# Masked attention of a small transformer layer: features 32 columns a head, turned together, products in four row tiles

## What was changed

Features stand in 32 columns a head, 24 of them used, so that a turn's queries and keys are turned by four transposes into one bank. The high part is made from that bank by ScalarE, the low part by VectorE, and the product of a head is three products of 24 rows (high with high, high with low, low with high) for each half of the keys, two heads interleaved. Both sums go to the two halves of one bank and are copied by one instruction of VectorE. Scores and products take banks 2, 3 and 7. ScalarE copies the turned queries and the outputs, VectorE no more. The half squares of the log features get their own 8 columns a bank in place of being summed into the 192. The order of the lead and of the turns is new. In the experts' part the high part of the rows is made by GpSimd and the low part by VectorE, before by ScalarE and GpSimd. The diff, cut to its core, with the removed lines of longer functions left out, since they stand in the kernel above:

```diff
-        FQ = view(bigw, 8192, [P, RT, H, 3 * M])
-        FK = [view(bigw, 12800, [P, 2, H, 3 * M]), view(kw_, 4736, [P, 2, H, 3 * M])]
+        fq = [view(bigw, 8192 + 1024 * b, [P, 2, H, 32]) for b in range(B)]
+        fk = [view(bigw, 10240 + 1024 * b, [P, 2, H, 32]) for b in range(B)]
...
-        PG = view(kw_, 0, [P, 2, GH * L])
+        PG = view(kw_, 0, [P, GH, L + P])
...
-        FQT = sb("FQT", [P, GH, L], F32R, over="Vg", off=4 * 1024)
-        FKT = sb("FKT", [P, GH, L], F32R, over="Vg", off=4 * 2048)
+        FH = sb("FH", [P, 2, L], F32R, over="Vg", off=4 * 1024)
+        FL = sb("FL", [P, 2, L], F32R, over="Vg", off=4 * 1536)
+        OTb = view(ptw, 2560, [P, 2 * L])
...
         def logs_out_act(act, b, side):
             for q in range(2):
                 act.wait_ge(s_logs, 4 * b + 2 * side + q + 1)
-                o = (fk if side == 0 else fq)[b][:, q]
-                act.activation(o, log_bank(b, side, q).rearrange("p (h m) -> p h m", m=M), ACT.Copy).then_inc(s_logs_read, 1)
+                act.activation((fk if side == 0 else fq)[b][:, q, :, 0:M], log_bank(b, side, q), ACT.Copy)
+                act.activation(halfsq[side][:, 2 * b + q, :], half_squares(b, side, q), ACT.Copy).then_inc(s_logs_read, 1)
...
+            logs_out_act(act, 0, 0)
+            copy_T(act, "K", 0)
+            features_exp(act, 0, 1)
+            high_act(act, 2, False, 3)
+            features_exp(act, 0, 0)
+            high_act(act, 3, False, 4)
             for side in range(2):
+                rows_out_act(act, 1, side)
+            copy_T(act, "Q", 1)
+            copy_T(act, "K", 1)
             for side in range(2):
                 logs_out_act(act, 1, side)
...
+            f = fq[b][:, q, :, 0:M]
+            if b == 0:
+                dve.wait_ge(s_logs, 2 + q + 1)
+                src, h = log_bank(0, 1, q), half_squares(0, 1, q)
+            else:
+                dve.wait_ge(s_logs_read, 4 + q + 1)
+                src, h = f, halfsq[1][:, R, :]
+            link_dve(dve.tensor_reduce(qmx[:, R, :], src, AX.X, ALU.max))
+            dve.tensor_tensor(qls[:, R, :], qmx[:, R, :], h, ALU.subtract)
+            dve.tensor_tensor(f, src, qmx[:, R, :].unsqueeze(2).broadcast_to([P, H, M]),
                               ALU.subtract).then_inc(s_less_q, 1)
...
+                bank = ps[:, LOG_BANKS[b][side][q], :]
                 for k in range(KT):
-                    o = log_bank(b, side, q)[:, 8 * M * k:8 * M * k + 8 * M]
-                    pe.matmul(o, xT[:, side, k, at], projb, start=True, stop=False)
-                    mm = pe.matmul(o, x2T[:, side, k, at], halfb, start=False, stop=True)
+                    pe.matmul(bank[:, 8 * M * k:8 * M * k + 8 * M], xT[:, side, k, at], projb, start=True, stop=True)
+                    mm = pe.matmul(bank[:, H * M + 8 * k:H * M + 8 * k + 8], x2T[:, side, k, at], halfb, start=True, stop=True)
                 mm.then_inc(s_logs, 1)
...
-            SGB = (2, 3) if masked else (2, 3, 7)
+            SGB = [(2, 3, 7)[n % 3] for n in range(len(sg))]
+            if masked:
+                SGB[0:4] = (2, 3, 2, 3)
+                SGB[4:] = [(7, 2, 3)[n % 3] for n in range(len(sg) - 4)]
...
+                    def features_T(g):
                         b, hg = divmod(g, 4)
+                        if hg == 0:
+                            pe.wait_ge(s_feat_exp, 2 * b + 2)
+                        o = bank_T("F", g)
+                        for side, f in enumerate((fq, fk)):
                             for q in range(2):
+                                mm = pe.transpose(o[:, L * side + P * q:L * side + P * q + P],
+                                                  f[b][:, q, 4 * hg:4 * hg + 4, :].rearrange("p h m -> p (h m)"), identf[:, :])
                         mm.then_inc(ts["a_t"], 1)
...
+                    def features(g, pair):
+                        units = [(j, sg_bank(("G", g, j))) for j in pair]
+                        if pair[0] == 0:
+                            pe.wait_ge(*read(use_no["F", g]))
+                        for n, (x, y) in enumerate(((FH, FH), (FH, FL), (FL, FH))):
+                            for k in range(2):
+                                for j, o in units:
+                                    rows = slice(32 * j, 32 * j + M)
+                                    mm = pe.matmul(o[:, L * k:L * k + L - P * k], x[rows, 1, P * k:P * k + P],
+                                                   y[rows, 0, P * k:L], start=(n == 0 and k == 0), stop=(n == 2),
+                                                   skip_group_check=True)
+                                    if n == 2 and k == 1:
+                                        mm.then_inc(ts["a_s"], 1)
+                    def sums(g, k):
+                        pe.wait_ge(*after("a_exp", 2 * g + k + 1))
+                        if masked and k == 0:
+                            pe.wait_ge(*after("a_sr", sg_no["G", g, GH - 1] + 1))
                         if k == 0 and g >= 1:
+                            pe.wait_ge(*after("a_acc", g))
                         b, hg = divmod(g, 4)
                         for j in range(GH):
                             h = 4 * hg + j if masked else hg
+                            at = L * head_at(j)
+                            v = V2[:, 2 * b + k, VW * h:VW * h + 32]
+                            mm = pe.matmul(ps[32 * j:32 * j + 32, 6, 0:L], v, PTn[:, k, at:at + L],
+                                           start=(k == 0), stop=(k == 1), skip_group_check=True)
+                        for j in range(GH if masked else 0):
+                            h = 4 * hg + j
+                            v = V2[:, 2 * b + k, VW * h:VW * h + 32]
+                            mm = pe.matmul(ps[32 * j:32 * j + 32, 6, L + P * k:2 * L], v, PG[:, j, L * k:L * k + L - P * k],
+                                           start=False, stop=(k == 1), skip_group_check=True)
+                        mm.then_inc(ts["a_pv"], 1)
...
                         logs_pe(pe, 0, 1)
+                        qkv_pe(pe, 3)
                         pe.wait_ge(s_logs_read, 2)
                         rows_T("Q", 0)
                         rows_T("K", 0)
-                        qkv_pe(pe, 3)
+                        key_max_T("KM", 0)
                         scores_q(0, 0)
-                        key_max_T("KM", 0)
+                        key_max_T("KB", 0)
                         qk_T_pe(pe, 1)
-                        key_max_T("KB", 0)
                         scores_q(0, 1)
+                        rows_T("Q", 1)
+                        rows_T("K", 1)
...
                         if has_i:
                             scores_q(i, 0)
                         if has_g:
+                            features_T(g)
                             rows_T("QT", g)
                         if has_i:
                             scores_q(i, 1)
                         if has_g:
                             scores_k(g, 0)
+                            features(g, (0, 1))
                         if i + 1 < NG:
                             rows_T("Q", i + 1)
+                        if has_o:
+                            sums_T(o)
+                        if has_g:
+                            features(g, (2, 3))
+                            scores_k(g, 1)
+                        if i + 1 < NG:
                             rows_T("K", i + 1)
+                        if i in (1, 2):
+                            key_max_T(("KM", "KB")[i - 1], 1)
                         if has_g:
+                            sums(g, 0)
+                            sums(g, 1)
...
+                def sums_out(eng, g):
+                    eng.wait_ge(*after("a_pv", 2 * g + 2))
+                    if g >= 1:
+                        eng.wait_ge(*read(use_no["O", g - 1]))
+                    if masked:
+                        eng.tensor_copy(OTb, ps[:, 6, :]).then_inc(ts["a_acc"], 1)
...
+                    def features_high(g):
+                        n = use_no["F", g]
+                        act.wait_ge(*after("a_t", n + 1))
+                        act.activation(FH.rearrange("p a n -> p (a n)"), bank(n), ACT.Identity,
+                                       bias=small_eps).then_inc(ts["a_fh"], 1)
                     if masked:
                         lead_act(act, copy_T)
+                        for i in range(1, NG + 2):
+                            g, o = i - 1, i - 2
+                            has_g = 0 <= g < NG
+                            if has_g:
+                                features_high(g)
+                                copy_T(act, "QT", g)
+                                exps(g, 0)
+                            if i + 1 < NG:
+                                copy_T(act, "Q", i + 1)
+                            if o >= 0:
+                                outputs(act, o)
+                            if has_g:
+                                exps(g, 1)
```

(163 more changed lines are left out.)

247 lines of the change are left out of this document (39 added, 208 removed).

## What the kernel has to compute

```python
def _L0_attn_ref(x, Wqkv_w, Wqkv_b, proj, out_w, out_b):
    B, L, D_MODEL = (2, 256, 256); H = 16; DH = 16; M = 24; WINDOW = 128
    def _sb_features(x, proj, is_query):
        xh = x * math.sqrt(SCALE)
        x_dash = jnp.einsum('bhld,md->bhlm', xh, proj)
        diag = 0.5 * jnp.sum(xh * xh, axis=-1, keepdims=True)
        log_feat = x_dash - diag
        stab = max of log_feat over m (queries) or over l and m (keys)
        return (jnp.exp(log_feat - stab) + EPS, stab)
    ...
    global_out_cumsum = jnp.einsum('bhnm,bhnm->bhn', q_prime, jnp.cumsum(k_prime, axis=-2))
    kv = jnp.cumsum(k_prime[..., :, :, None] * v[..., :, None, :], axis=-3)
    global_out = jnp.einsum('bhlm,bhlmd->bhld', q_prime, kv)
    g_scores = jnp.einsum('bhmd,bhnd->bhmn', q_prime, k_prime) * SCALE + mask
    global_qk = jnp.where(g_scores <= 0, 0.0, g_scores)
    l_scores = jnp.einsum('bhmd,bhnd->bhmn', q, k) * SCALE + mask
    QK_lse = logsumexp(l_scores, axis=-1, keepdims=True)
    ...
    local_score = jax.nn.softmax(l_scores - log_norm, axis=-1) - global_qk * g_prime_scale
    out = jnp.einsum('bhmn,bhnd->bhmd', local_score, v) + global_out * g_prime_scale
    return out.transpose(0, 2, 1, 3).reshape(b, l, dm) @ out_w.T + out_b
```

## Where the time went without the edit

| | us |
|---|---|
| time, median of 3 (778.99 to 780.77) | 780.4 |
| profiled execution | 787.77 |
| its span | 785.7 |
| TensorE busy (matmul) | 700.2 |
| VectorE busy | 515.4 |
| ScalarE busy | 462.7 |
| GpSimd busy | 98.6 |
| masked attention, about 459 to 606 | 147 |

### Its profile

One profiled execution on the slowest core, in us unless ns is written; L12 is line 12 of the kernel. 1 busy time (PEld: TensorE's weight loads), 2 busy tenths in 40 slices (PEclk: granted clock), 3 DMA queues, 4 the chain that ended last, 5 costly groups with the idle time before them and its releaser, 6 DMA issues. The chain is left out here.

```text
span 785.7 us, 14929 instructions
## 1 busy us (share of the span) xinstructions
PE 700.2 (89%) x5974; PEld 436.7 (56%) x5974; DVE 515.4 (66%) x974; ACT 462.7 (59%) x651; POOL 98.6 (13%) x167
## 2 busy tenths in 40 slices
PE   5878999999999999999999989888887579859995
PEld 4543455654555555555555556645554455449883
DVE  5697798877888777988894025656653666653224
ACT  3522687777777777778788955445545244542222
POOL 1203300013300122200045000200000010030000
PEclk9995799999999999999999989889999776967998
DMA  8887065425633454345620000330000060000000
GB/s 299 141 128 126 1 80 68 56 43 82 81 43 54 68 81 62 42 62 82 81 63 2 2 0 1 110 118 1 1 2 1 0 213 2 1 15 1 1 1 27
DMA packets 23867, 44.02 MB, mean 56 GB/s; under 512 B 8824, under 2 KB 17272, under 8 KB 20916
## 3 DMA queue, kind: packets, MB, share of 16 engines
q1 hardware_dynamic: 22840, 42.30, 30.0%
q10 hardware_dynamic: 960, 0.79, 0.4%
HBM read 17.13 MB, written 0.52 MB: 22 GB/s over the span
## 5 line engine op out<-in xcount | busy, mean ns | idle before, releaser
L664 DVE TENSOR_REDUCE mx<-ps 128x1 f32<-128x512 f32 x448 | 282.4, 685 | 57.2 <-PE ps L776 56.5
L598 ACT ACTIVATE PT<-ps 128x1024 f32<-128x1024 f32 x256 | 259.9, 1025 | 60.2 <-PE ps L794 59.5
L810 PE MATMUL ps<-PT,Vg 128*32 128x256 f32 x2048 | 160.6, 392 | 0.9 <-issue 0.7
L776 PE MATMUL ps<-stack,QSx 48*128 48x512 f32 x512 | 137.8, 508 | 5.3 <-DVE mx L670 3.8
L794 PE MATMUL ps<-QTx,stack 50*128 50x256 f32 x1024 | 113.5, 288 | 4.8 <-ACT QTx L619 2.5
L794 PEld LDWEIGHTS ps<-QTx,stack 50*128 50x128 f32 x1024 | 104.1, 189 | 21.7 <-ACT PT L598 8.3
L776 PEld LDWEIGHTS ps<-stack,QSx 48*128 48x128 f32 x512 | 55.0, 189 | 105.9 <-DVE mx L664 56.8
L810 PEld LDWEIGHTS ps<-PT,Vg 128*32 128x32 f32 x2048 | 42.3, 108 | 36.7 <-ACT PT L598 2.2
L1585 DVE TENSOR_REDUCE Qg<-ps 128x2 f32<-128x512 f32 x64 | 41.1, 685 | 16.5 <-PE ps L1343 16.2
L1528 ACT ACTIVATE PT<-ps 128x1024 f32<-128x1024 f32 x32 | 32.8, 1025 | 17.2 <-PE ps L1367 16.7
L670 DVE TENSOR_REDUCE mx<-ps 128x2 f32<-128x1024 f32 x32 | 37.5, 1219 | 7.0 <-PE ps L776 7.0
(11 more groups left out here) (288 smaller groups left out, 861.9 us busy)
## 6 DMA issues: line engine op xcount, KB each, us to landing
stack<-kpt SPq DMA_DIRECT2D x180, 128.0 KB, 4.6
ctxn<-in_ctx_dram SPq DMA_DIRECT2D x8, 512.0 KB, 10.7
ctxT<-in_L_ffn_w_dram SPq DMA_DIRECT2D x8, 512.0 KB, 7.6
big<-in_L_ffn_w_dram SPq DMA_DIRECT2D x8, 512.0 KB, 7.3
stack<-kpt SPq DMA_DIRECT2D x20, 64.0 KB, 2.8
kpt<-in_L_attn_Wqkv_w_dram SPq DMA_DIRECT2D x1, 768.0 KB, 5.0
X<-in_x_dram SPq DMA_DIRECT2D x1, 512.0 KB, 4.7
out_dram<-X SPq DMA_DIRECT2D x2, 256.0 KB, 2.1
```

Source lines behind the costliest of these rows:

```text
L598: act.activation(PTs[s % 4], ST[s % 2], ACT.Exp, scale=SCALE).then_inc(s_probs, 1)
L664: dve.tensor_reduce(mx[:, g % 2, u % 8, u // 8:u // 8 + 1], max_bank(n), AX.X, ALU.max).then_inc(s_max_reduced, 1)
L776: pe.matmul(max_bank(n), QSx[t, g % 2, r // 2, :], stack[t, g % 2, r // 4, 512 * c:512 * c + 512], start=True, stop=True).then_inc(s_max_s ...
L810: mm = pe.matmul(ACC[32 * j:32 * j + 32, 0:L], Vg[:, g % 2, v0:v0 + 32], PTs[s % 4][:, L * j:L * j + L], start=(t == 0), stop=(t == SPG - 1))
```

## Forecast, written ahead of the run

The prediction took TensorE, with waits for the copies it needs, to set the masked attention's pace. It summed 780.4 - 13 (turns) - 3 (lead) - 0.5 (experts) = 764 us, between 754 and 775 us.

## Timing with the edit

The edit saved 2.8% of the run time.

| | before | after |
|---|---|---|
| time, median, us | 780.59 | 760.29 |
| range, us | 778.99 to 788.13 | 758.59 to 761.92 |
| profiled execution, us | 787.77 | 761.92 |
| its span, us | 785.7 | 760.2 |
| a steady turn of the masked attention, us | 12.30 | 9.34 |

The ratio of the times is 0.9718, with a 95% interval of 0.9677 to 0.9759: 20.3 us less by the medians.

The account below looks back on a forecast made before the run.

Parts of the forecast that it names:

- The turn: Masked attention, eight turns of four heads: 12.30 us each falls to 10.0 to 11.7, taken as 10.7, 13 us in all.
- the wait for key features: Masked attention turn: TensorE's 0.82 us wait for ScalarE's copy of turned key features goes, with three feature copies removed.
- VectorE, held up until the sums at the end of a turn: Masked attention turn: all sums come behind the last mask, so VectorE must wait there; a turn comes to 10.0 to 11.7 us.
- The transposes: Masked attention turn: twelve of sixteen feature transposes removed, groups of four about every 0.5 us, so 1.5 us less.
- The products: Masked attention turn: 24 third-depth products replace 8 taking 1.3 us; about 1.8 us if row-tile pairs overlap, 3.4 if not.
- The lead: Before the first turn's scores: log features' square term becomes 8 wide from 192, bank copies stand later; 3 us less.
- The experts: Experts' part: GpSimd's 2.48 us subtraction, which stretches small VectorE operations to 1.19 us, moves away; half a microsecond net.
- The way to the other side: Masked turns: products don't overlap and VectorE's longer wait drops TensorE's clock; turn 13 us, time about 783; slower overall 0.09.

## Looking back

### Why the prediction was right, and where its steps were off

The forecast was 764 us between 754 and 775 us; 760.29 us were measured. The main cause of the gain: in a steady turn of the masked attention TensorE lost all its waits (1.71 us) and 1.25 us of its work, so that a turn of 12.30 us became one of 9.34 us in which it is busy without a pause. Neither of the two parts tried alone in the old kernel does that. With twelve of the sixteen feature transposes left out alone, it took 784.51 us beside 782.05 us; with the third bank alone (both sums sharing one), 780.88 us beside 783.35 us. The waits stand one behind another in TensorE's fixed order (key features from ScalarE, masks and copies from VectorE), and when one goes, another grows. With the third bank alone the 0.77 us for a mask went, and 0.63 us for VectorE's copy of the queries came. With the transposes alone 1.24 us of work went and 0.39 us of waits came, and a lower clock in some turns took the rest. Taken out of the new kernel, the pieces are dear: two banks in place of three raised the ratio from 0.9718 to 0.9955, sixteen transposes to 0.9858, VectorE's copies of the queries to 0.9881. Together that is 0.054, more than the whole gain of 0.028: two banks bring back 1.35 us of waits in a turn, the copies 0.79 us, the transposes 1.32 us of work, and with two banks, and in half of the executions with the copies, a lower clock comes on top.

- The turn, "10.0 to 11.7 us, I take 10.7": it took 9.34 us, less than the lowest bound, and the gain of a turn was 2.96 us and not 1.6 us. The terms that the forecast names (transposes -1.5 us, the wait for key features -0.82 us, products +0.5 us) make 10.5 us; VectorE, held up until the sums at the end of a turn, was to lengthen that. What failed is the waits. VectorE did wait, for 2.00 us, but TensorE never waited for VectorE: besides the 0.82 us the 0.77 us for a mask and 0.12 us of short waits went too. The work fell by 1.25 us, where the terms make 1.0 us.
- The transposes: 1.5 us less a turn was forecast. Putting twelve back cost 1.32 us, so the size was nearly right, but only in the new kernel. In the old one the turn fell by 0.85 us at the full clock, since the waits grew by 0.39 us, and in two of four middle turns, at a clock of 0.86, by nothing.
- The products: "1.8 us if pairs in different row tiles overlap, 3.4 us if they don't". Measured were 1.7 us with the heads alternating and 2.2 us with them one after another; the second price was too high. The Trainium skill, "TensorE: Matmul & The Clock Gate", "The mechanism" in the part on packing small matmuls, says that TensorE pulls a weight load ahead of matmuls in flight when it goes to another row group or to the background weight buffer. The 0.28 us that alternating saves for twelve products agrees with the first in direction; loads for the same 128 rows ran beside products too, as both were busy for the whole 4.30 us of the first batch's log features.
- The lead: 3 us were forecast for half the log features' work, and its stretch fell by 2.2 us, but for other reasons. The price was too high: at the full clock, in the first batch, 8-wide products in place of 192-wide ones saved 0.97 of 5.27 us; the weight loads, as many as before, filled the time that was left. That they set the pace is likely, but was not tried. In the second batch they saved nothing: 7.9 us in place of 7.6 us, because the granted clock was 0.55 and not 0.70, behind a pause of 2 us. The gain was mostly an earlier start.
- The experts: half a microsecond net was forecast, 0.6 us measured. The small VectorE operations lost 1.8 us and the part up to the gathering 2.7 us, and the gathering, at a granted clock of 0.70 in place of 0.84, gave 2.2 us back. So the net is no proof of the forecast's working. The Trainium skill, "SBUF — State Buffer", "Who interferes with whom", says that a VectorE instruction with two inputs in SBUF contends with a GpSimd instruction that reads SBUF. The traces agree: 1.19 us beside GpSimd's subtraction, 0.19 us without it.
- The way to the other side was a clock that falls with VectorE's longer waits in each turn. The clock did fall, but not there: the steady turns had 1.00. The first turn had 0.65 in place of 0.95, and took 13.37 us where the second took 9.66 us; in the last turns the sums ran twice for 3.1 us in place of the 1.7 us of a steady turn.

That the forecast came within 4 us is in part luck. The steady gain in all eight turns would make eight times 2.96, or 23.7 us, and with it the forecast's own sum would be 753 us, just outside its range. In the traces the turns gave 19.1 us: 0.4 us the first, 5.6 us the second, 11.9 us the four steady ones, and 1.3 us the rest, where 2.9 us went into the sums at the lower clock. So a turn's gain taken too small was set off by turns that gave less. The new order of the turn, the single copy of both sums, the lead and the experts' part were not run by themselves, so which of them took away which wait is in part open.

### What to carry to other kernels

Count an engine's work and its waits in one steady turn apart. While an in-order engine waits in several places of a turn, removing one wait, or some of its work, may give little, and the parts of a change can't be judged one at a time; once it waits nowhere, each instruction counts in full. So besides cutting work look at a bank more, at which engine copies, and at where in its order the copy stands. And price narrow products by rows of such products, not by their columns.

### What the runs showed of the hardware that was not expected

- Less work came with a lower clock. With twelve transposes fewer in the old kernel, two of four middle turns that had a granted clock of 1.00 had 0.86, and the last stretch of the turns 0.73, before 1.00; the mean over ten executions was 0.914 to 0.932, beside 0.931 to 0.946. Most features were old data there, and whether that bears on the clock was not tried. The changed kernel with two banks in place of three, which changes no data, had 0.913 to 0.928, beside 0.928 to 0.936 with three, and 0.925 to 0.939 with three and sixteen transposes.
- After 50 us of unbroken work, pauses of up to 0.4 us were followed by 3.4 us at a mean granted clock of 0.55.
- Products of 24 rows in two alternating row tiles follow each other every 0.07 us, head by head every 0.09 us.
- Of 32 products on 128-column weights, making sixteen 8 columns wide in place of 192 took 0.97 us from 5.27 us at the full clock; the weight loads were busy for 4.30 of the 4.30 us left.
